# A Perceiver layer on one core: context and q, k, v weights loaded with two neighbouring features per partition

## The chip, the cores and the metric

The kernel runs on one core of one Trainium2 chip. The metric is the device time of one execution in microseconds, as the median of several runs. TensorE multiplies, VectorE (DVE), ScalarE (ACT) and GpSimd (POOL) work on tiles in SBUF and PSUM, and transfers are issued by SyncE (SP), ScalarE and GpSimd, each into a queue of its own; all of them are carried by the same 16 DMA engines.

## The reference

The layer takes x (2 samples of 256 tokens, 256 features) and a context of 4096 tokens a sample, of which the causal mask leaves the first 256 in use. It adds three parts in turn to x, each on a normalised x.

```python
x = x + cross_attention(layernorm(x), ctx, ctx)   # 16 heads of 16, causal, q, k, v and output with bias
x = x + attention(layernorm(x))                   # one head of 1024, causal
x = x + ffn(layernorm(x))                         # gated, ternary weights, activations rounded to 8 bits
# in the first part:
q = x_norm @ Wq.T + bq;  k = ctx @ Wk.T + bk;  v = ctx @ Wv.T + bv
```

All inputs are fp32. The three projections sum over 256 features, so any assignment of the features to two groups of 128 gives the same sum, if the weights and the activations use the same one.

## The kernel before

Everything is in SBUF once; the 512 tokens of both samples are four tiles of 128 tokens (T = 512, NT = 4), and the 256 features are two groups of 128 partitions (KT = 2). Each engine has one program written out by hand, with semaphores between them. The launch lays out transposed copies in HBM: ctx_t is 256 features by 512 tokens, and wq_t, wk_t, wv_t are 256 features by 256 columns. In the loads that the change touches, `(k p)` means that partition p holds the features p and 128 + p, so each partition gets two rows from places far apart in HBM: two runs of 1 KB for a weight, two of 2 KB for ctx.

**SP** issues the loads of x, bqk, wq, wv, then the second part's query and key weights (wsq and wsk, from the arguments w_q and w_k, 1 MB each, one run of 8 KB per partition). Then it moves k's and q's stacks: the kernel splits k and q into three bf16 parts each and copies these from SBUF to SBUF into stacks of 96 rows (`stack_k`, `stack_q`, L291 and L300), so that one matmul of bf16 gives the product in fp32 precision. SP has four of k's six transfers and seven of q's twelve, then wsv, wso, and later the remaining weights and the output. **ScalarE** issues wk, ctx and bvo, and later four transfers of q's stack. bvo is the two bias rows bv and bo, which are read from HBM by all 128 partitions (2 KB each). **GpSimd** makes constants, issues two transfers of k's stack and one of q's, then waits for bvo and adds bo to x (xbo, L384), and then works on the causal selections.

**TensorE** begins with matmuls on constants (L550), waits for ctx and wk, and runs the k projection (`project_k`, L561), the transposes of the normalised x (`xn_turn`, L553, four per sample), the q projection (`project_q`, L577), the v projection (L594) and the first pieces of a product of wsq and wsk (L603). Then it waits for k's stack and the first sample's q stack (`stacked(0)`), and runs the scores (`l1`, L627 and L631), whose maxima VectorE takes (L1028). From there the order of the work is fixed to the end. **VectorE** normalises x (L959 to L978), splits k (L994 to L998) and q (L1003 to L1009: a subtraction, a cast to bf16 and a second subtraction for each sample), and then waits for bvo to add bv to v (L1021). The cast of a sample (L1007) releases ScalarE's transfers of q's stack, the subtraction behind it (L1009) releases SP's third one (slot 5 of sample 0).

Of the kernel before, what the change touches and what calls it, by code (L numbers as in the profile page):

```python
# [24 lines left out]
P = 128  # L25
NB = 2
L = 256
D = 256
# [4 lines left out]
KT = D // P  # L33
# [4 lines left out]
QT = L // P  # L38
# [24 lines left out]
def perceiver_layer(nc, x, ctx_t, wq_t, wk_t, wv_t, wo_t, bqk, bvo, w_q, w_k, w_v, wo2_t, wg_t, wu_t, wd_t, out):  # L63
    with ExitStack() as ctx:
        def sb(name, shape, dt=F32):
            return ctx.enter_context(nc.sbuf_tensor(name, shape, dt))
# [5 lines left out]
        def view(region, at, shape, dt=F32):  # L72

            n = 1
            for d in shape:
                n *= d
            words = n // 2 if dt == BF16 else n
            flat = region[:, at:at + words]
            flat = flat.bitcast(dt) if dt != F32 else flat
            if len(shape) == 2:  # L80
                return flat.rearrange("p (a b) -> p a b", a=shape[0])
            if len(shape) == 3:
                return flat.rearrange("p (a b c) -> p a b c", a=shape[0], b=shape[1])
            return flat
# [4 lines left out]
        ctx_sb = view(in_region, NT * D, [KT, T])  # L89
# [3 lines left out]
        wq_sb, wk_sb = (view(wqk_x_region, i * KT * D, [KT, D]) for i in range(2))  # L93
        attn_t = view(wqk_x_region, 0, [NB, KT, L])
        xn3 = view(wqk_x_region, 0, [NT, D])
        wv_sb, wo_sb = (sb(n, [P, KT, D]) for n in ("wv_sb", "wo_sb"))
        bqk_sb = sb("bqk_sb", [P, 2, KT])
        bvo_sb = sb("bvo_sb", [P, 2, D])
# [16 lines left out]
        ident32 = sb("ident32", [P, P])  # L115
# [12 lines left out]
        xn = view(xn_region, 0, [NT, D])  # L128
# [58 lines left out]
        def bank(i, n=512):  # L187
            return ps[:, i, 0:n]
# [97 lines left out]
        def stack_k(eng, who):  # L286

            for s in K_QUEUE[who]:
                c = K_SLOTS[s]
                eng.wait_ge({"a": k_evac, "b": kb_done, "c": kc_done}[c], KT)  # L290
                eng.dma_start(k_stack[s:SLOT_ROWS:SLOTS, :, :], k_part[c]).then_inc(k_dma[who], 16)  # L291

        def stack_q(eng, who, b):
            for s in Q_QUEUE[b][who]:
                c = Q_SLOTS[s]
                if c == "a":
                    eng.wait_ge(q_evac, KT * (b + 1))
                else:
                    eng.wait_ge(qb_done if c == "b" else qc_done, b + 1)
                eng.dma_start(q_stack[s:SLOT_ROWS:SLOTS, b], q_part[c][:, b]).then_inc(q_dma[who][b], 16)  # L300
# [20 lines left out]
        @block.sync  # L321
        def _(sp):
            def load(name, dst, src):
                sp.dma_start(dst, src).then_inc(ld[name], 16)

            load("x", x_sb[:], x.rearrange("b (t p) d -> p (b t) d", p=P))
            load("bqk", bqk_sb[:], bqk.rearrange("p (a m) -> p a m", a=2))
            load("wq", wq_sb[:], wq_t.rearrange("(k p) n -> p k n", p=P))
            load("wv", wv_sb[:], wv_t.rearrange("(k p) n -> p k n", p=P))
            load("wsq", wsq_sb[:], w_q.rearrange("(p k) n -> p k n", p=P))  # L330
            load("wsk", wsk_sb[:], w_k.rearrange("(p k) n -> p k n", p=P))
            stack_k(sp, "sp")
            for b in range(NB):
                stack_q(sp, "sp", b)
            load("wsv", wsv_sb[:], w_v.rearrange("(p k) n -> p k n", p=P))
            load("wso", wso_sb[:], wo2_t.rearrange("(p k) n -> p k n", p=P))

            def stack_shift(b):
                sp.wait_ge(sht_evac, b + 1)
                sp.dma_start(q_stack[SLOT_ROWS:STACK, b], shift_t[:, b, :]).then_inc(shift_dma[b], 16)  # L340

            stack_shift(0)
            load("wo", wo_sb[:], wo_t.rearrange("(k p) n -> p k n", p=P))
            load("wg", wg_sb[:], wg_t.rearrange("(k p) n -> p k n", p=P))
            load("wu", wu_sb[:], wu_t.rearrange("(k p) n -> p k n", p=P))
            load("wd", wd_sb[:], wd_t.rearrange("(k p) n -> p k n", p=P))
            stack_shift(1)
            for r in range(NT):
                sp.wait_ge(o_done, r + 1)
                sp.dma_start(out[r // QT, (r % QT) * P:(r % QT + 1) * P, :], o_sb[:, r, :]).then_inc(o_dma, 16)  # L350
            sp.wait_ge(o_dma, 16 * NT)
# [52 lines left out]
        def _(act):  # L404
            def load(name, dst, src):
                act.dma_start(dst, src).then_inc(ld[name], 16)

            load("wk", wk_sb[:], wk_t.rearrange("(k p) n -> p k n", p=P))
            load("ctx", ctx_sb[:], ctx_t.rearrange("(k p) t -> p k t", p=P))
            load("bvo", bvo_sb[:], bvo.partition_broadcast(P))  # L410

            def fetch(function):

# [129 lines left out]
        def _(pe):  # L543
# [8 lines left out]
            def turn(dst, src, ident):  # L552
                return mm(dst, src, ident, start=True, stop=True, is_transpose=True)  # L553
# [10 lines left out]
            def xn_turn(b):  # L564
                pe.wait_ge(xn_done, QT * (b + 1))
                for k in range(KT):
                    for qt in range(QT):
                        last = turn(bank(b)[:, k * L + qt * P:k * L + (qt + 1) * P],
                                    xn[:, QT * b + qt, k * P:(k + 1) * P], ident32[:])
                last.then_inc(xt_done, 1)  # L570

            def project_q(b):
# [10 lines left out]
            project_k(0)  # L583
            project_k(1)
            xn_turn(0)
            xn_turn(1)
            pe.wait_ge(ld["wq"], 16)
            project_q(0)
# [745 lines left out]
```

## Time and profile before

| what | us |
|---|---|
| median of 3 runs | 114.12 (113.89 to 116.16) |
| the profiled execution's own time | 114.22 |
| its span, first to last instruction | 112.1 |
| TensorE busy | 93.9 (84% of the span) |
| VectorE busy | 82.8 (74%) |
| ScalarE busy | 40.7 (36%) |
| GpSimd busy | 31.1 (28%) |

The profiled execution took 2.1 us beside its span, before the first and after the last instruction. All start times in the rows below count from the span's start. Busy times of engines overlap, so they don't add up to the span; what sets the end is read from the chain of waits.

### The profile page before, as it was taken

The numbers are of one execution on the slowest core, as the hardware profiler recorded it, in microseconds if no ns is written. First come the engines' busy times: TensorE is split into PE (matmuls) and PEld (weight loads), VectorE is DVE, ScalarE is ACT, GpSimd is POOL, SyncE is SP. The second block draws the span as 40 slices with busy tenths as digits, with TensorE's granted clock in tenths as the row PEclk, the third lists the DMA queues.
The fourth block names the chain that finished last, engine by engine and source line by source line (L and its number), as shares of the span: only waits on it lengthen the run. The fifth ranks groups of instructions, "written<-read, shape, count | busy, mean of one in ns | idle before, by whom it ended". The sixth has DMA issues, their size and how long they took to land.

```text
span 112.1 us, 1703 instructions
## 1 busy us (share of the span) xinstructions
PE 93.9 (84%) x640; PEld 67.4 (60%) x640; DVE 82.8 (74%) x172; ACT 40.7 (36%) x80; POOL 31.1 (28%) x50
## 2 busy tenths in 40 slices
PE   1989899701999899999999989997879988757990
PEld 1973688500677488755688458885759622225980
DVE  0067959920469999949899767669966789999991
ACT  1302541000000106946764832305521974643450
POOL 7962077000000002737348850002020030044400
PEclk9999999995589999999999999999999999999999
DMA  3999999999991029991000000000000000000013
GB/s 40 347 250 408 417 251 232 233 207 233 305 403 50 0 76 341 420 357 49 0 0 6 3 0 0 6 0 0 0 0 0 0 0 0 0 0 0 6 56 131
DMA packets 7389, 13.52 MB, mean 121 GB/s; under 512 B 726, under 2 KB 5302, under 8 KB 6870
## 3 DMA queue, kind: packets, MB, share of 16 engines
q1 hardware_dynamic: 5910, 11.19, 31.7%
q10 hardware_dynamic: 1264, 1.57, 5.6%
q0 software_dynamic: 208, 0.66, 2.6%
q8 instruction: 5, 0.08, 0.3%
q14 instruction: 2, 0.02, 0.0%
HBM read 9.70 MB, written 0.52 MB: 91 GB/s over the span
## 4 chain that ended last, share of the span: by engine, by line
PE 55%; DMA 12%; DVE 12%; ACT 11%; issue 4%; POOL 3%; ACTq 1%
PE ps L603 9%; DMA q_region<-probs_region 7%; PE ps L553 6%; DMA in_region<-ctx_t 6%; PE ps L668 5%; DVE negmax L1028 5%; PE ps L684 5%; PE ps L631 3%; PE ps L561 3%; PE ps L714 3%; PE ps L827 3%; PE ps L732 3%; PE ps L627 3%; PE ps L790 3%; ACT probs_region L493 2%
## 5 line engine op out<-in xcount | busy, mean ns | idle before, releaser
L1028 DVE TENSOR_REDUCE negmax<-ps 128x4 f32<-128x1024 f32 (+1 forms) x12 | 14.1, 1219 | 8.0 <-PE ps L631 7.9
L392 POOL TENSOR_SCALAR_AFFINE_SELECT probs_region<-probs_region 128x256 f32<-128x256 f32 x16 | 8.4, 528 | 29.3 <-ACT probs_region L452 28.9
L627 PE MATMUL ps<-mask,ident 128*128 128x256 bf16 (+1 forms) x24 | 8.4, 349 | 5.9 <-DMA q_region<-probs_region 5.9
L452 ACT ACTIVATE probs_region<-ps 128x512 f32<-128x512 f32 x16 | 9.1, 598 | 8.5 <-PE ps L668 8.4
L376 POOL TENSOR_TENSOR rstd<-vareps,minus_half 128x2 f32<-128x2 f32 (+2 forms) x6 | 4.2, 709 | 25.2 <-DVE vareps L973 25.2
L603 PE MATMUL ps<-wqk_region 128*128 128x256 f32 x32 | 9.8, 403 | 0.0
L631 PE MATMUL ps<-k_region,q_region 96*128 96x128 bf16 (+1 forms) x64 | 9.6, 263 | 0.0
L790 PE MATMUL ps<-tern,xq_t 128*128 128x512 bf16 x32 | 8.1, 380 | 1.8 <-ACT probs_region L493 1.3
L603 PE MATMUL ps<-wvo_region 128*128 128x256 f32 x32 | 9.1, 391 | 0.0
L444 ACT ACTIVATE shift_t<-ps 48x256 bf16<-48x256 bf16 x2 | 0.7, 370 | 21.6 <-PE ps L553 21.6
L668 PE MATMUL ps<-q_region,k_region 99*128 99x256 bf16 (+1 forms) x64 | 8.5, 247 | 0.1
L631 PEld LDWEIGHTS ps<-k_region,q_region 96*128 96x128 bf16 x64 | 6.3, 108 | 2.4 <-issue 1.4
L627 PEld LDWEIGHTS ps<-mask,ident 128*128 128x128 bf16 x24 | 2.5, 103 | 7.6 <-issue 6.6
L550 PE MATMUL ps<-ones,ident 128*128 128x128 f32 x22 | 5.1, 428 | 2.3 <-POOL ident L365 2.3
L668 PEld LDWEIGHTS ps<-q_region,k_region 99*128 99x128 bf16 x64 | 4.8, 99 | 3.4 <-ACT probs_region L452 1.0
L790 PEld LDWEIGHTS ps<-tern,xq_t 128*128 128x128 bf16 x32 | 2.6, 97 | 6.1 <-issue 2.4
L392 POOL TENSOR_SCALAR_AFFINE_SELECT wqk_region<-wqk_region 128x512 f32<-128x512 f32 x8 | 5.2, 650 | 3.6 <-ACT wqk_region L452 3.6
L550 PEld LDWEIGHTS ps<-ones,ident 128*128 128x128 f32 x22 | 4.8, 331 | 2.3 <-POOL ident L365 2.3
L493 ACT ACTIVATE probs_region<-ps,gscale 128x512 f32<-128x512 f32 x8 | 5.1, 684 | 2.9 <-PE ps L790 2.9
L400 POOL TENSOR_SCALAR k_region<-probs_region,hqs 128x1024 f32<-128x1024 f32 x3 | 3.4, 1122 | 9.8 <-DVE hqs L1163 9.8
L603 PEld LDWEIGHTS ps<-wvo_region 128*128 128x128 f32 x32 | 5.3, 190 | 0.8 <-issue 0.4
L553 PE MATMUL ps<-ident,k_region 128*128 128x128 f32 x32 | 4.1, 277 | 1.9 <-POOL k_region L400 1.9
(138 smaller groups left out, 206.4 us busy)
## 6 DMA issues: line engine op xcount, KB each, us to landing
wqk_region<-w_q SPq DMA_DIRECT2D x1, 1024.0 KB, 9.8
wqk_region<-w_k SPq DMA_DIRECT2D x1, 1024.0 KB, 12.6
k_region<-probs_region SPq DMA_DIRECT2D x4, 256.0 KB, 5.8
wvo_region<-w_v SPq DMA_DIRECT2D x1, 1024.0 KB, 9.4
wvo_region<-wo_t SPq DMA_DIRECT2D x1, 1024.0 KB, 11.7
wg_sb<-wg_t SPq DMA_DIRECT2D x1, 1024.0 KB, 5.9
wu_sb<-wu_t SPq DMA_DIRECT2D x1, 1024.0 KB, 8.0
wd_sb<-wd_t SPq DMA_DIRECT2D x1, 1024.0 KB, 10.4
```

The costliest lines, as they stand in the source:

```text
L392: pool.affine_select(out=diag, in_=diag, compare_op=ALU.is_ge, fill=0.0, base=0, pattern=[[0, unit[2]], [1, P]], channel_multiplier=-1).th ...
L452: act.activation(l2_probs(b, L2_UNITS[n]), l2_bank(b, n, L2_UNITS[n]), ACT.Exp, scale=X_SCALE)\
L493: act.activation(silu[:, r, half * 512:(half + 1) * 512], bank(GATE_BANK[r] + half), ACT.Silu, scale=gscale[:, r:r + 1]).then_inc(silu_don ...
L550: mm(bank(i, P), ident32[:], ones32[:], start=True, stop=True)
L553: return mm(dst, src, ident, start=True, stop=True, is_transpose=True)
L603: last = mm(dst[:, m * D:(m + 1) * D], left[:, k, m * P:(m + 1) * P], right[:, k, :], start=(k == 0), stop=(k == JT - 1))
L627: mm(heads[:, :, nk - P:nk], ident16[:], mask16[:].unsqueeze(1).to_broadcast([P, half, P]), start=True, stop=False, skip_group_check=True)
L631: last = mm(heads[:, i, :], q_stack[0:SLOT_ROWS, b, h, qt * P:(qt + 1) * P], k_stack[0:SLOT_ROWS, h, b * L:b * L + nk], start=False, stop= ...
L668: last = mm(dst[:, i, :], k_stack[0:STACK, h0 + i, b * L + kt * P:b * L + (kt + 1) * P], q_stack[0:STACK, b, h0 + i, kt * P:L], start=True ...
L684: last = mm(dst[32 * j:32 * j + 32, kt * P:L], v_ext[:, QT * b + kt, h, :], rhs, start=(kt == 0), stop=(kt == QT - 1), tile_position=(0, 3 ...
L790: last = mm(bank(first + j), xq_t[:, r, k, :], wt[:, k, j * 512:(j + 1) * 512], start=(k == 0), stop=(k == KT - 1))
L1028: dve.tensor_reduce(negmax[:, b, qt, h0:h0 + nh], banks(l1_slot(n), 2).rearrange("p (h k) -> p h k", h=nh), AX, ALU.max, negate=True).then ...
```

## The change

The loads of wq, wv, wk and ctx take `(p k)` in place of `(k p)`: partition p now holds the features 2p and 2p + 1, which are neighbours in HBM, so each partition gets one run of 2 KB for a weight and one of 4 KB for ctx. To match, the transposes of the normalised x take every second column (`k:D:KT`), so that group k holds the features 2p + k. The projections' own code is the same. The load of bvo leaves ScalarE's queue, where it was third, and is issued by SP behind wsk (the argument `w_k`), ahead of k's and q's stacks. wo and the later weights are loaded as before.

```diff
             load("x", x_sb[:], x.rearrange("b (t p) d -> p (b t) d", p=P))
             load("bqk", bqk_sb[:], bqk.rearrange("p (a m) -> p a m", a=2))
-            load("wq", wq_sb[:], wq_t.rearrange("(k p) n -> p k n", p=P))
-            load("wv", wv_sb[:], wv_t.rearrange("(k p) n -> p k n", p=P))
+            load("wq", wq_sb[:], wq_t.rearrange("(p k) n -> p k n", p=P))
+            load("wv", wv_sb[:], wv_t.rearrange("(p k) n -> p k n", p=P))
             load("wsq", wsq_sb[:], w_q.rearrange("(p k) n -> p k n", p=P))
             load("wsk", wsk_sb[:], w_k.rearrange("(p k) n -> p k n", p=P))
+            load("bvo", bvo_sb[:], bvo.partition_broadcast(P))
             stack_k(sp, "sp")
...
-            load("wk", wk_sb[:], wk_t.rearrange("(k p) n -> p k n", p=P))
-            load("ctx", ctx_sb[:], ctx_t.rearrange("(k p) t -> p k t", p=P))
-            load("bvo", bvo_sb[:], bvo.partition_broadcast(P))
+            load("wk", wk_sb[:], wk_t.rearrange("(p k) n -> p k n", p=P))
+            load("ctx", ctx_sb[:], ctx_t.rearrange("(p k) t -> p k t", p=P))
...
                     last = turn(bank(b)[:, k * L + qt * P:k * L + (qt + 1) * P],
-                                xn[:, QT * b + qt, k * P:(k + 1) * P], ident32[:])
+                                xn[:, QT * b + qt, k:D:KT], ident32[:])
```

## Rows read from the trace of the kernel before

**Rows 1.** The page's forty slices of 2.8 us: granted clock, DMA share, throughput.

```profile
PEclk9999999995589999999999999999999999999999
DMA  3999999999991029991000000000000000000013
GB/s 40 347 250 408 417 251 232 233 207 233 305 403 50 0 76 341 420 357 49 0 0 6 3 0 0 6 0 0 0 0 0 0 0 0 0 0 0 6 56 131
```

**Rows 2.** The chain that ended last, in time: start, duration, what.

```profile
1.34 6.31 DMA in_region<-ctx_t
7.69 3.71 PE ps L561 x8
...
12.75 1.98 PE ps L577 x8
...
16.54 2.56 DVE probs_region L1007
19.12 0.64 ACTq L300
19.80 7.47 DMA q_region<-probs_region
...
31.88 5.78 DVE negmax L1028 x5
```

**Rows 3.** DMA issues: queue, operation, count, KB each, us from issue to landing.

```profile
in_region<-x SPq DMA_DIRECT2D x1, 512.0 KB, 4.9
bvo_sb<-bvo ACTq DMA_DIRECT2D x1, 256.0 KB, 7.7
wqk_region<-w_k SPq DMA_DIRECT2D x1, 1024.0 KB, 12.6
```

**Rows 4.** DMA throughput in forty slices of 0.25 us, from 2 to 12 us.

```profile
GB/s 152 111 127 135 229 352 377 389 385 366 378 335 412 377 385 393 356 266 246 262 168 160 188 135 221 299 356 344 463 487 356 418 393 328 459 459 459 393 426 328
```

**Rows 5.** Queues from 3.3 to 4.0 us (q1 SP, q10 ScalarE): packets, MB, share.

```profile
q1 hardware_dynamic: 139, 0.14, 57.3%
q10 hardware_dynamic: 120, 0.12, 49.3%
```

**Rows 6.** Queues from 5.3 to 5.7 us: ctx alone.

```profile
q10 hardware_dynamic: 75, 0.15, 103.9%
```

**Rows 7.** Queues from 7.7 to 8.2 us: bvo on q10, wq on q1.

```profile
q10 hardware_dynamic: 31, 0.06, 60.3%
q1 hardware_dynamic: 37, 0.04, 25.6%
```

**Rows 8.** DMA issues from 19.0 to 20.2 us: SP's third transfer of q.

```profile
q_region<-probs_region SPq DMA_DIRECT2D x1, 128.0 KB, 6.6
```

**Rows 9.** Timeline, several engines: start, duration, engine, line, what [idle before].

```profile
0.80 0.43 SPq L324 DMA_DIRECT2D in_region<-x  x1
1.88 0.49 ACTq L406 DMA_DIRECT2D bvo_sb<-bvo  x1
3.73 0.49 SPq L324 DMA_DIRECT2D wqk_region<-w_k  x1
9.02 1.38 DVE L978 TENSOR_SCALAR xn_region<-in_region,mv,rstd 128x256 f32<-128x256 f32 x4 [1.23 <-POOL rstd L376]
11.23 1.04 PE L553 MATMUL ps<-ident,xn_region 128*128 128x128 f32 x8
12.14 3.08 SPq L291 DMA_DIRECT2D k_region<-probs_region  x4
15.88 0.53 POOL L300 DMA_DIRECT2D q_region<-probs_region  x1 [0.74 <-ACT probs_region L428]
16.43 2.36 POOL L384 TENSOR_TENSOR xbo<-in_region,bvo_sb 128x1024 f32<-128x1024 f32 x1
19.84 0.55 SPq L300 DMA_DIRECT2D q_region<-probs_region  x1
20.63 0.43 DVE L1007 CAST probs_region<-probs_region 128x512 bf16<-128x512 f32 x1
27.51 0.58 PE L627 MATMUL ps<-mask,ident 128*128 128x512 bf16 x1 [5.88 <-DMA q_region<-probs_region]
```

## Prediction

> **What bounds the kernel now.** I read the page's forty slices first, then the chain of waits in order of time, then the landings, the DMA throughput of the first microseconds, and last the timeline around the instructions that the chain names. In the slices [rows 1] the reader is to see that the DMA engines are at nine tenths or more from 2.8 us to about 36 us: the start of the kernel is one long DMA phase. Its throughput is not constant, around 400 GB/s in the slices where the large weights come in and 207 to 251 GB/s in the five after 14 us, where the rows of the stacked k and q are moved from SBUF to SBUF. At the end of this phase stands the longest idle time of TensorE: its next matmul begins at 27.51 us after 5.88 us of waiting for a q_region transfer [rows 9]. In the chain [rows 2] follow one path to it: ctx landing at 7.65 us, eight matmuls of the k projection to 11.40, the q projection from 12.75, a VectorE cast at 16.54 that takes 2.56 us, ScalarE's issue of the b half of q's stack at 19.12 and 19.80, and 7.47 us until that lands at 27.27. From 31.88 the chain is VectorE's maxima and then TensorE in a fixed order to the end, with no load of this change in it. So the change is worth what it does to 27.27 us.
>
> Two rows explain that path. The cast takes 0.43 us when it comes a second time, at 20.63; the first one runs beside GpSimd's 2.36 us addition for xbo, begun at 16.43, and ends 0.31 us after that ends at 18.79 [rows 2, 9]. That addition needs bvo. And the transfers share engines by turns: with 1 KB packets on both queues, 139 and 120 packets went through in 0.7 us; later, with 2 KB of bvo on one and 1 KB of wq on the other, 31 and 37 in 0.5 us [rows 5, 7]. The counts stay near each other whatever the packets weigh.
>
> **Longer runs.** A 1 KB packet takes 0.493 x 0.7 us x 16 / 120 = 46 ns, a 2 KB packet 1.039 x 0.4 us x 16 / 75 = 89 ns [rows 5, 6]. Two short ones against one long one: 3 ns saved. The three weights are 768 KB, 24 long packets on each of 16 engines, so 0.08 us of engine time in all. For ctx at 4 KB there is no row; it can't be dearer than two of 2 KB, and at the 459 GB/s of the best slices of large packets [rows 4] it would be 143 ns in place of 177, times 8 per engine: 0 to 0.27 us. Together 0.1 to 0.35 us; the size of the run is not where the effect lies. The turns are. While x comes on SP's queue in 1 KB packets, ScalarE's queue now brings twice, then four times as much per turn. Today x has landed at 0.80 + 4.9 = 5.7 us and ctx at 7.65 [rows 2, 3, 9]. The bytes of x, wk and ctx (1.25 MB) are mostly in by 6.0 us, the sum of the first sixteen slices being 1.23 MB [rows 4]; the order in which they finish turns round. With 46 ns for x and about 170 ns for ctx in each turn, ctx's last data come at about 5.9 us, and ctx lands between 6.6 and 7.65 us; I take 6.9, 0.75 earlier. x finishes behind it and lands 0.4 to 1.2 us later; I take 0.8.
>
> The Trainium skill's page DMA: Bandwidth & Descriptors, in its section on queues, rings and completion order, says that each engine goes round its queues packet by packet. The near-equal counts above agree; an equal split by bytes would have left x where it is.
>
> What comes of it on the path: the k projection is 3.71 us behind ctx, so it ends at 10.65. The turns of xn begin today at 11.23, behind it, though xn was ready at 10.40 [rows 9]; x 0.8 later makes that 11.2. The first sample's two tiles are ready 0.7 us (half of 1.38) before that, so its turns run at 10.65 and the second's at 11.2 to 11.7, where today they end at 12.27. The q projection thus moves forward by 0.3 to 0.8 us; I take 0.5. The bias rows bqk, behind x, are needed by the copy after the first half of the k projection, about 9.5 us now, and stay covered; if x came over 1.3 us later, the gain would be gone and little more.
>
> **The strided turns.** The eight transposes now load their weights with every second fp32. They take 1.04 us [rows 9], half of it ahead of the first sample's projection. No strided load is in this trace. Bounds: nothing, or half speed, 0.5 us on the path and 1.0 us in all; a gain is excluded, since no element fewer is read. I take nothing, as the count of columns is the same. The Trainium skill's page SBUF — State Buffer says of cachelines that a step of up to four fp32 is free; by it the term is zero too, and no run here shows it yet.
>
> **The bias rows bvo, moved.** They leave ScalarE's queue, where their issue took 0.49 us at 1.88 and delayed nothing (its first copy waits for half the k projection), and come on SP's queue behind wsq and wsk, ahead of the k stacks. SP issues them at about 4.2 us and then waits until 12.14 for its first stack, so the 0.5 us of issue is hidden [rows 9]. VectorE's wait for them stands behind the second cast of 20.63 us. GpSimd's stands at 16.41, and behind it are only selections of exponentials, which come after the maxima of 31.88.
>
> On the engines they matter. A packet of bvo takes 0.603 x 0.5 us x 16 / 31 = 156 ns, against 89 for ctx's of the same size [rows 6, 7]; all 128 read the same 2 KB of HBM. In the eleven slices from 6.0 to 8.75 us 664 KB moved, 242 GB/s; at the 385 of the slices before it they would have taken 1.7 us, so 1.0 us is lost there [rows 4]. Taken out, with 0.7 us for its own bytes, the loads behind come 1.7 us earlier, wsk at 14.4 in place of 3.73 + 12.6 = 16.3 [rows 3, 9]. Put back behind wsk, with no other queue to fill in, bvo costs 8 x 89 ns = 0.7 us at least; at the rate seen, 62 packets a us, 2.1 us. So the stacks begin between 1.2 us earlier and 0.4 later. I take 1.5 us, near the upper end since its own row is the nearer one: about 0.3 earlier with the longer runs. bvo lands between 15.1 and 16.5 us; I take 15.9.
>
> That is just when GpSimd arrives: 16.43 - 0.5 = 15.9, and the cast is ready at 16.0. With bvo there first, xbo begins 0.1 us ahead of the cast as today, the cast waits as today, and ScalarE issues its part of q 0.5 us earlier, because the whole chain is.
>
> **The sum.** 27.27 - 0.5 = 26.8 us for the last transfer of the first sample's q; the other late one, SP's third, issued at 19.84 and landing 6.6 later at 26.4, stays below it [rows 8, 9]. From there all moves together: the granted clock is at half between about 25 and 31 us [rows 1], since the idle time stays near 6 us, and the first units of scores run at it before and after. Span 111.6, time 113.7 against this execution's 114.22, which is 0.1 above the median of 114.12. A measurement of this kernel tells about 2% (2.3 us) from no change; this is less.
>
> **Rivals.**
> First, the cast wins. If bvo lands after about 16.0 us, the cast begins before xbo and takes 0.43 us; ScalarE issues at 16.5 instead of 18.6, early enough to be out of the way. Then SP's third transfer is last. It waits for VectorE's subtraction behind the cast, which may now meet xbo: 16.5 + 2.36 + 0.69 = 19.5, landing at 26.1. That is 1.15 us off 27.27, time 113.1; against it, my middle for bvo's landing, with 0.1 us between the two cases. The Trainium skill's page SBUF — State Buffer, section on who interferes with whom, has it that whichever of GpSimd and a VectorE operation of two ports begins first holds the shared ports for its whole instruction; the cast that ended just behind xbo agrees, and by that rule the outcome hangs on the 0.1 us above.
> Second, slower: the broadcast holds up the stacks. Behind wsk all 16 engines read the same rows at once, and there is no other queue. If it then takes more than about 2.0 us, it costs more than its removal gave; at 3 us (375 ns a packet, where 156 was seen with some ten engines on it) the stacks begin 1.0 us later, the phase is saturated behind them, and the first scores begin about 0.8 us later: 115.0. For it: the packets' doubled time. Against: the 62 a us seen already would do.
> Third, the change does nothing, because ctx's rows are cut into pieces and x and ctx land as before: 114.1.
>
> **Chances.** Forecast 0.45, the cast wins 0.28, the slow broadcast 0.17, nothing 0.10. The range takes in the first rival with the loads' best case (0.6 us below it) and the second: 112.5 to 115.0. Faster by over 2%, below 111.84, would need the first rival and a stack phase over a microsecond shorter at once: 0.06. Slower by over 2%, above 116.4: 0.04.
>
> **What would show it.** In the profile after: x landing after 6 us and ctx before 7.2; the turns of L553 starting before 11.0, eight of them still 1.04 us without waits (a strided load that costs would show there); throughput no longer falling at 7 us, but a dip behind wsk; bvo landing near 16; the cast of L1007 long or short according to whether L384 began first; the first L627 at about 27.0. I am wrong if the first scores move by over a microsecond, or if they move and the end does not.

## The result, and the profile after

The changed kernel takes 110.84 us in the median (109.71 to 111.06, 4 runs) against 114.0 us before: a ratio of 0.971, interval 0.962 to 0.980. The forecast was 113.7 us, the range 112.5 to 115.0; the kernel is faster by more than the range allowed. The profiled execution took 111.0 us, its span 108.9 us, 3.2 less than before. Ratios here are formed over each kernel's executions within 1.5% of its fastest, so where the clock splits a kernel's executions into groups they can stand nearer to 1 than the medians do.

First the page's slices after, beside [rows 1]: granted clock, DMA share, throughput.

```profile
PEclk9999999997599999999999999999999999999999
DMA  2999999999950099950000000000000000000013
GB/s 35 332 420 421 361 267 245 230 232 297 418 214 3 11 301 420 377 165 5 0 6 0 3 0 0 6 0 0 0 0 0 0 0 0 0 0 0 6 68 125
```

The third slice, 5.4 to 8.2 us, has 420 GB/s where it had 250. The chain in time, beside [rows 2], shows where this arrives:

```profile
1.27 6.13 DMA in_region<-ctx_t
7.45 3.71 PE ps L561 x8
...
12.51 1.98 PE ps L577 x8
...
16.30 2.57 DVE probs_region L1007
18.88 0.63 ACTq L300
19.55 4.78 DMA q_region<-probs_region
...
29.83 4.63 DVE negmax L1028 x4
```

Up to ScalarE's issue everything is only 0.24 us earlier, the slow cast included. Then the transfer issued at 19.55 lands after 4.78 us instead of 7.47. The timeline, beside [rows 9], has the first scores 2.94 us earlier, at 24.57 instead of 27.51, and that is 2.94 of the 3.2 us of span:

```profile
10.99 1.11 PE L553 MATMUL ps<-ident,xn_region 128*128 128x128 f32 x8
...
15.64 0.53 POOL L300 DMA_DIRECT2D q_region<-probs_region  x1 [0.74 <-ACT probs_region L428]
...
16.19 2.36 POOL L385 TENSOR_TENSOR xbo<-in_region,bvo_sb 128x1024 f32<-128x1024 f32 x1
...
20.40 0.43 DVE L1007 CAST probs_region<-probs_region 128x512 bf16<-128x512 f32 x1
...
24.57 0.38 PE L627 MATMUL ps<-mask,ident 128*128 128x512 bf16 x1 [3.19 <-DMA q_region<-probs_region]
```

Now the loads. Landings, beside [rows 3], and the throughput from 2 to 12 us, beside [rows 4]:

```profile
wqk_region<-w_k SPq DMA_DIRECT2D x1, 1024.0 KB, 9.8
...
in_region<-x SPq DMA_DIRECT2D x1, 512.0 KB, 4.8
...
bvo_sb<-bvo SPq DMA_DIRECT2D x1, 256.0 KB, 9.9
```

```profile
GB/s 115 111 94 111 225 262 389 393 385 389 389 369 450 295 475 393 402 393 402 377 401 500 459 418 336 524 393 459 426 295 524 393 492 426 295 492 459 426 426 295
```

The fall to 135 to 266 GB/s between 6.25 and 8.25 us is gone, and wsk lands at 3.66 + 9.8 = 13.5 us instead of 16.3. bvo, behind it with only the stacks to follow, costs little more than its own bytes: from 12.5 to 13.1 us its packets took 0.926 x 0.6 us x 16 / 101 = 88 ns each at most (113 less the 12 small ones; one of the 101 is a longer packet of wsk), against 156 in [rows 7]. Eight of them on each engine are 0.7 us.

```profile
DMA packets 113, 0.21 MB, mean 355 GB/s; under 512 B 12, under 2 KB 12, under 8 KB 112
...
q1 hardware_dynamic: 113, 0.21, 92.6%
```

The rest of the 2.94 us is in the stack transfers. Each of the 16 DMA engines adds one to a load's semaphore when its share is in, so the trace has sixteen times for each load. For the last load ahead of the stacks the eighth of the sixteen came at 14.76 us before (wsk) and at 13.69 after (bvo). From there to the landing of the first sample's q the two traces give, in one row each (duration first, throughput last):

```profile
14.76:27.27 12.51, 6.86 (x32) 5.70 (x30) 7.22 (x10) 1.67 (x4) 3.28 (x3) 0.90 1.08 225
```

```profile
13.69:24.33 10.64, 7.69 (x36) 6.43 (x34) 7.58 (x11) 1.68 (x4) 4.11 (x4) 1.00 1.07 245
```

So 1.07 us comes from the earlier start. The other 1.87 us is the phase itself, and it can be divided in two ways. By bytes: 12.51 us x 225 GB/s = 2.81 MB before, 2.61 MB after. The 0.2 MB less are transfers of the second sample that no longer go ahead of the first sample's last one: the stretches hold 1195 and 960 packets of 1 KB, and the first sample's own on these two queues are 640. At 225 GB/s they are 0.9 us; the remaining 2.61 MB go at 245 instead of 225 GB/s (1.0 us). By engines: of the last sixteen of the 32 increments of ScalarE's two transfers, the eighth came at 25.62 us before and at 23.81 after, the last at 27.27 and 24.33. So 1.1 us is the last engine's distance from the middle one (1.65 instead of 0.52), and 0.7 us is a phase that was longer for the middle one too. In it single packets took longer before (1 KB packets on average 83 ns on SP's queue and 86 on ScalarE's, after 78 and 74); the traces don't show why. Where the distance comes from is in the sixteen times. The second column is the distance at the first load, x; the fifth is the distance at GpSimd's transfer of the first sample's q, in the middle of the stacks:

| kernel | x: first to last, apart | wsk: first to last of 16, us | wsk: apart | q on GpSimd's queue: apart | first scores, us | median, us |
|---|---|---|---|---|---|---|
| before | 1.02 | 14.25 to 16.31 | 2.06 | 2.22 | 27.51 | 114.0 |
| before, once more (e5) | 0.66 | 14.07 to 17.96 | 3.89 | 2.82 | 27.59 | 115.3 (1 run) |
| bvo read twice (e6) | 0.70 | 15.35 to 18.45 | 3.10 | 2.02 | 29.32 | 117.5 |
| bvo on SP ahead of wq (e10) | 0.70 | 14.29 to 15.84 | 1.55 | 1.71 | 26.19 | 113.7 |
| long runs only (e2) | 0.64 | 13.95 to 15.30 | 1.35 | 0.71 | 25.05 | 111.7 |
| bvo between wsq and wsk (e13) | 0.36 | 14.02 to 15.17 | 1.15 | 0.91 | 25.07 | 112.6 (1 run) |
| bvo as 128 copies (e4) | 0.96 | 13.57 to 14.60 | 1.03 | 0.30 | 24.61 | 110.6 |
| bvo moved only (e1) | 1.02 | 12.83 to 13.83 | 1.00 | 0.46 | 24.68 | 109.4 |
| after | 0.37 | 12.85 to 13.49 | 0.64 | 0.53 | 24.57 | 110.8 |
| after, once more (e12) | 1.36 | 12.54 to 13.89 | 1.35 | 0.36 | 24.94 | 111.2 |

The engines had come apart. In the first six rows, which are those with a fall of throughput, the distance grows by 0.7 to 3.2 us from x to wsk; in the last four by at most 0.3. The distance at wsk alone does not decide: in e12 the last increment was late from x on, and wsk's increments stand as far apart as e2's, but by the stacks the engines had closed up. In those four traces the DMA engines have a moment to spare between the loads and the stacks: counted from the packets' own times, in quarter microseconds between 12 and 17 us, the engines' busy share falls to 0.78 in after, 0.67 in e4, 0.60 in e1 and 0.26 in e12, all between 13 and 14 us. In the six above it stays at 0.90 or more. That this pause is what lets a late engine catch up is my reading, which no run tests alone. The scores wait for the last of the sixteen: before, it came 1.65 us behind the middle, and by then the others were already moving the second sample's transfers.

### The profile page after: what moved, and what is told of

The parts are those of the page before. It is cut to its first block, busy times and chain, and to the rows that moved or that the text cites. A ratio compares the mean times of both kernels' runs of the same rounds, so it can differ in the third digit from the quotient of the medians.

```text
span 108.9 us, 1702 instructions
## 1 busy us (share of the span) xinstructions
PE 92.9 (85%) x639; PEld 66.8 (61%) x640; DVE 82.9 (76%) x172; ACT 40.7 (37%) x80; POOL 31.1 (29%) x50
## 4 chain that ended last, share of the span: by engine, by line
PE 58%; DVE 11%; ACT 11%; DMA 10%; issue 4%; POOL 3%; ACTq 1%
PE ps L603 9%; PE ps L553 7%; PE ps L668 6%; DMA in_region<-ctx_t 6%; PE ps L684 5%; DMA q_region<-probs_region 4%; DVE negmax L1028 4%; PE ps L631 4%; PE ps L561 3%; PE ps L714 3%; PE ps L827 3%; PE ps L732 3%; PE ps L790 3%; PE ps L627 3%; ACT probs_region L493 2%
## 5 line engine op out<-in xcount | busy, mean ns | idle before, releaser
L1028 DVE TENSOR_REDUCE negmax<-ps 128x4 f32<-128x1024 f32 (+1 forms) x12 | 14.1, 1219 | 4.9 <-PE ps L631 4.9
L550 PE MATMUL ps<-ones,ident 128*128 128x128 f32 x22 | 4.2, 377 | 2.3 <-POOL ident L366 2.3
L959 DVE BATCH_NORM_STATS2 stats<-in_region 128x6 f32<-128x256 f32 x4 | 1.4, 414 | 5.6 <-DMA in_region<-x 5.6
L603 PEld LDWEIGHTS ps<-wqk_region 128*128 128x128 f32 x32 | 5.4, 199 | 0.3
## 6 DMA issues: line engine op xcount, KB each, us to landing
wd_sb<-wd_t SPq DMA_DIRECT2D x1, 1024.0 KB, 10.9
```

The lines of the kernel that those rows point to most:

```text
L603: last = mm(dst[:, m * D:(m + 1) * D], left[:, k, m * P:(m + 1) * P], right[:, k, :], start=(k == 0), stop=(k == JT - 1))
L1028: dve.tensor_reduce(negmax[:, b, qt, h0:h0 + nh], banks(l1_slot(n), 2).rearrange("p (h k) -> p h k", h=nh), AX, ALU.max, negate=True).then ...
```

## The experiments

**Which half of the change does it: e1 and e2.** e1 moves bvo and leaves the runs; e2 has the long runs and the strided turns, with bvo in its old place.

```diff
# e1, to the kernel before; e2 is the rest of the change without these lines
             load("wsk", wsk_sb[:], w_k.rearrange("(p k) n -> p k n", p=P))
+            load("bvo", bvo_sb[:], bvo.partition_broadcast(P))
...
-            load("bvo", bvo_sb[:], bvo.partition_broadcast(P))
```

> Only bvo moves behind wsk; the weights and ctx keep their two short runs per partition. Theory A (bvo beside wq was what slowed the loads and pulled the 16 engines out of step): wsk lands near 13.9 us instead of 16.3, the first scores begin near 24.9, time 111 to 111.7. Theory B (the run length did it): the loads land as before, scores near 27.5, time 113.5 to 114.2.

> Only the longer runs and the strided turns; bvo stays third in ScalarE's queue. Theory A: the throughput falls to some 160 to 200 GB/s around 7 us as before, wsk lands after 15.5 us, time 113.3 to 114. Theory B: no fall, wsk near 14, time 111 to 111.7.

e1: 109.42 us, ratio to before 0.964 (0.951 to 0.977). Its throughput from 2 to 12 us has no fall:

```profile
GB/s 123 98 74 184 250 332 377 373 377 385 391 372 387 410 385 356 397 365 361 361 344 414 475 426 315 463 459 393 492 295 459 492 360 492 295 459 492 393 459 328
```

The move alone gives all of it: the scores begin at 24.68 us, 0.11 after the whole change's. That its median is lower than the changed kernel's, and than the 111 to 111.7 expected, is the clock: three of its four executions kept it at full (109.32 to 109.49, the changed kernel's one 109.71), the fourth took 111.53. e2: 111.69 us, ratio 0.989 (0.967 to 1.010), which doesn't tell it from before; but its trace has the scores at 25.05 us, and only three slices below 300 GB/s from 5 us on where there were nine:

```profile
GB/s 20 4 16 184 307 197 242 381 397 381 381 395 408 381 459 459 377 385 361 385 393 360 303 180 213 188 418 426 467 377 492 459 426 360 459 393 524 393 426 426
```

So neither theory holds as it was put: the move is enough, and long runs without it also take away most of the disturbance, in the one trace that there is. The two don't add up. Why longer runs shorten the fall stays open.

**The slow cast: e3.** GpSimd waits for both casts of q before xbo.

```diff
             pool.wait_ge(ld["bvo"], 16)
+            pool.wait_ge(qb_done, NB)
```

> The changed kernel with GpSimd's addition xbo held until the second cast of q is done. If the slow cast is still on the path: it takes 0.43 us, ScalarE issues its part of q's stack near 16.8 instead of 18.9, the scores begin 0.4 to 1 us earlier, time 109.8 to 110.5. If the queues alone set the moment: the cast is short and the scores begin at 24.6 as in the changed kernel, time 110.8.

```profile
16.78 0.43 DVE L1008 CAST probs_region<-probs_region 128x512 bf16<-128x512 f32 x1
...
17.24 3.66 ACTq L300 DMA_DIRECT2D q_region<-probs_region  x4
...
24.59 0.38 PE L628 MATMUL ps<-mask,ident 128*128 128x512 bf16 x1 [2.73 <-DMA q_region<-probs_region]
```

The cast is short, ScalarE issues 1.64 us earlier than in the changed kernel, and the scores begin at 24.59, as they did at 24.57; the last of q's transfers that they need landed at 24.24 instead of 24.33. The second expectation held: the queues set the moment. The median, 110.15 us, lies within the spread of the changed kernel. The chain of waits named the cast because it follows the transfer that landed last back to its issue; that the queues were full all the way between is not in the chain.

**What makes bvo slow: e4, e5, e6.** e4 lays bvo out 128 times in HBM; e5 is the kernel before, unchanged; e6 reads bvo a second time into an unused tile, behind the first.

```diff
# e4
-            load("bvo", bvo_sb[:], bvo.partition_broadcast(P))
+            load("bvo", bvo_sb[:], bvo)
# e6
             load("bvo", bvo_sb[:], bvo.partition_broadcast(P))
+            act.dma_start(bvo_again[:], bvo.partition_broadcast(P)).then_inc(again, 16)
```

> The kernel before, with bvo laid out 128 times in HBM, so that each partition reads its own copy; queue and place as before. If all partitions reading the same 2 KB beside another queue is what slowed the packets: bvo's packets near 90 ns instead of 156, no fall of throughput at 7 us, time 111.5 to 112.5. If it is the place in the queue and the bytes there: packets slow as before, time 113.7 to 114.2.

> The kernel before once more, for a second trace of it. If bvo beside wq always does this: throughput falls below 250 GB/s between 6 and 9 us again, wsk lands after 15.5, the scores begin near 27.5. If the first trace was one unlucky execution: the loads land as in the changed kernel, the scores begin at 25.

> The kernel before with the same bias rows read a second time, into a tile that nobody uses, behind bvo in ScalarE's queue. Theory A (128 reads of the same rows beside another queue's loads cost by the packet, and pull the engines apart): the stretch of low throughput grows from about 2.5 to 4 us or more, wsk lands 1 to 2 us later than before, time 115 to 117. If only the extra 256 KB count: wsk 0.7 us later, time near 114.9.

e4, same bytes, same queue, same place: 110.58 us, ratio 0.972 (0.951 to 0.993), scores at 24.61, and no fall of throughput between 6 and 9 us:

```profile
GB/s 111 74 41 188 229 295 266 377 377 389 374 376 387 379 401 381 393 377 361 381 377 365 348 369 414 447 463 299 426 459 524 393 262 459 459 524 393 262 459 459
```

e6: 117.51 us, ratio 1.028 (1.012 to 1.044); its stretch below 300 GB/s is 3.5 us long instead of 2.25, somewhat less than the 4 that were expected:

```profile
GB/s 201 139 102 106 135 303 381 385 393 389 363 379 385 393 365 381 393 381 356 373 299 287 123 213 119 152 180 127 205 254 209 197 176 246 328 348 406 315 369 369
```

e5 has the fall again, shorter (four slices of 197 to 279 GB/s from 7.5 us), and the scores at 27.59, so the first trace was no accident. What costs in this place is that all partitions read the same 2 KB. In these three traces single packets also stick: the longest 8 KB packet of wsq took 0.99 us in the first trace, 2.05 in e5 and 1.67 in e6, against 0.37 at most in e1, e4 and after. The longest distances in the table, 2 to 3.9 us, are in these three. I take such a packet to be what leaves one engine that far behind; the traces don't tell which engine carried it. It isn't the only way to come apart: in e2, e10 and e13, which also have a fall, no such packet took over 0.39 us.

**But bvo behind wsk reads the same 2 KB and is fast: e10, e13, e14, e15.** Four other places for the same load: on SP ahead of wq, with short runs (e10); between wsq and wsk (e13); on ScalarE after its copies of q (e14); behind wsk as in the change, with wsv's 1 MB right behind it (e15).

```diff
# e10, on the kernel before, bvo taken from ScalarE
+            load("bvo", bvo_sb[:], bvo.partition_broadcast(P))
             load("wq", wq_sb[:], wq_t.rearrange("(k p) n -> p k n", p=P))
# e13, on the changed kernel, bvo taken from behind wsk
+            load("bvo", bvo_sb[:], bvo.partition_broadcast(P))
             load("wsk", wsk_sb[:], w_k.rearrange("(p k) n -> p k n", p=P))
# e14, on the changed kernel, bvo taken from SP
             q_copy(1)
+            load("bvo", bvo_sb[:], bvo.partition_broadcast(P))
# e15, on the changed kernel, wsv taken from behind the stacks
             load("bvo", bvo_sb[:], bvo.partition_broadcast(P))
+            load("wsv", wsv_sb[:], w_v.rearrange("(p k) n -> p k n", p=P))
```

> The kernel before, bvo on SP's queue ahead of wq, so that it runs beside ctx and wk of ScalarE's queue, earlier than in the kernel before. If bvo is slow wherever another queue's loads run beside it: throughput falls between 4 and 7 us, ctx lands later than 7.65, the engines come apart, time 113.5 to 115. If only its place beside wq or on ScalarE's queue made it slow: 111 to 111.7 as with bvo moved behind wsk.

> The changed kernel with bvo one place earlier, between wsq and wsk, on an otherwise empty machine of queues. If bvo is slow whenever reads of other HBM rows stand behind it in the queue: its stretch, from about 10 us, falls to 100 to 200 GB/s and wsk lands after 14 us, the engines apart. If it is slow only in the first 9 us or only beside another queue: some 84 ns a packet, 390 GB/s, wsk at 13.7 to 14.1, scores at 24.6.

> The changed kernel with wsv, 1 MB, moved from behind the stacks to right behind bvo. The stacks must wait 2.5 us for it, scores near 27, whatever bvo does. If reads of other rows behind bvo slow it: throughput falls to 100 to 200 GB/s at about 13 us for 1 us or more, and bvo lands at 15 us or later. If not: it stays at 390 GB/s and bvo lands near 14.1.

> The changed kernel with bvo issued by ScalarE behind its copies of q, at about 17 us, when the other queues carry only transfers from SBUF to SBUF. If another queue beside it is what slows it: 150 ns a packet or more, the scores later than 25.5. If reads of other HBM rows are what slows it: no slower than the stack packets beside it, the stacks begin 0.7 us earlier, the first cast takes 0.43 us, the scores begin at 23.8 to 24.5.

e10: 113.70 us, ratio 1.003 (0.994 to 1.012). The fall is there, seven slices of 98 to 246 GB/s from 6.25 us, but ctx beside it landed at 7.21 us, earlier than before and not later. Between 6.8 and 7.2 us only SP's queue moved anything, and that was bvo, at 0.846 x 0.4 us x 16 / 20 = 271 ns a packet:

```profile
q1 hardware_dynamic: 20, 0.04, 84.6%
```

So the theory that I had until then, another queue beside it, fell: bvo was alone and slower than ever. e13, with one load behind bvo and no other queue in use, at 10.2 to 10.9 us (two of the packets are small ones, so 177 ns each):

```profile
DMA packets 44, 0.09 MB, mean 123 GB/s; under 512 B 2, under 2 KB 2, under 8 KB 44
...
q1 hardware_dynamic: 44, 0.09, 66.3%
```

It is not the early time either, then. e15, one execution of 114.56 us, has bvo at the fast place with 1 MB put behind it; forty slices of 0.125 us from 11 to 16 us:

```profile
GB/s 197 590 393 262 655 197 590 393 262 655 197 262 328 393 262 213 66 98 197 115 344 688 229 590 344 393 524 262 590 393 328 524 262 655 328 459 524 131 721 262
```

It falls to 66 to 213 GB/s for 0.6 us from 12.9 us, where after had 88 ns a packet, and bvo's last engine comes at 14.50 instead of 14.12. The fall is shorter than the 1 us that I had put down, and bvo's landing is short of the 15 us; of the two expectations the measurement lies between. The scores at 27.36 are 2.8 us later, some 2.5 of them wsv's own. What e10, e13 and e15 share, against after and e1, is a load of other HBM rows queued behind the broadcast; in before and e2 such loads stand beside it, on SP's queue. I take it that reads of the next load are under way while the broadcast's packets are still being read, and that the two disturb each other; the runs show the condition, not the mechanism, and not why the fall is short in e2 and e15 and long in e10. e14 (scores at 25.20, one execution of 111.68 us) shows that another queue alone does not do it: beside stack transfers, from 20.5 to 21.5 us, bvo's packets took 0.706 x 1.0 us x 16 / 88 = 128 ns, no slower for their size than the stacks' own, and the first cast took 0.43 us. But the scores came later, not earlier. wsk's eighth increment was in at 12.95 us, 0.74 before bvo's in after, and yet the first packet of k's stack, whose transfer is issued at 11.96, started at 13.3; in the two half microseconds from 12.5 the engines' busy share was 0.16 and 0.42. The head start lay idle, and the 256 KB went into the full phase instead. So loads that end earlier than in the changed kernel gained nothing here.

**The half clock: e7, e8, e9, e11, e12, e16.** In the executions of the changed kernel (after and e12) with the clock at full throughout the span was 107.3 to 107.6 us, in those with one stretch at half clock 108.7 to 109.5. e7 fills TensorE's idle time with 11 small matmuls on constants, e8 is the same on e1; e9 has 4 wide ones and e3's wait, e11 the same with short runs, e16 has 3, e12 is the changed kernel itself.

```diff
             pe.wait_ge(xt_evac, NB)
+            keep_warm(11, 0)                                   # e7, e8
+            for _ in range(4):                                 # e9, e11; range(3) in e16
+                mm(bank(0), ident32[:], ctx_sb[:, 0, :], start=True, stop=True)
             stacked(0)
```

> The changed kernel with 11 further matmuls on constants in the idle time of TensorE ahead of the first scores. If the idle time's half clock costs the changed kernel 1.3 us in the executions that have it: the clock stays at full in all executions, spans 107.3 to 107.6, time 109.5 to 109.8. If not: 110.8 as before the addition, or later by what the matmuls overrun.

> Only bvo moved, runs short, with the same 11 further matmuls. With the clock full in all executions here and in the run beside it, the difference between the two is the run length's own: by my sum of packet times 0.1 to 0.35 us slower than with long runs; if the strided turns cost 0.07 us and the runs give nothing, the same or 0.1 us faster; time 109.4 to 109.9.

> The changed kernel with xbo held until the second cast, and 4 matmuls of 512 columns on constants in TensorE's idle time (8 instructions in place of the earlier 22). If the 22 instructions brought a fetch of code forward into the stack transfers and that cost the gain: the 16 KB fetch starts after 26 us, the scores begin at 24.2 to 24.7, the clock is full, spans 106.9 to 107.4, time 109.0 to 109.5. If filling the idle time itself delays the scores: they begin near 25.8 again, time 110.5.

> Short runs, bvo behind wsk, xbo held, 4 wide matmuls. Beside the same with long runs it shows the run length alone, with the clock full in both: 0.1 to 0.35 us slower by my packet sum; if ctx's landing is what the runs move (7.41 against 7.65), 0.2 us slower; if the runs give nothing, the same within 0.1.

> The changed kernel once more, on the same chip as the three beside it: 109.7 to 111.1, in two groups by whether the clock fell in the idle time (full clock 109.7, one half-clock stretch 111.0).

> The changed kernel with xbo held and 3 wide matmuls in the idle time instead of 4, which ended at 24.99 where the stacks had landed at 24.0. They should end at 24.1, the scores begin at 24.1 to 24.3, clock full, spans 106.2 to 106.8, time 108.3 to 108.9. If the clock falls again with less to do: 110.3.

e7 kept the clock at full in all four executions and won little, 110.54 us: the scores began at 25.84 though TensorE was done at 24.12.

```profile
21.50 2.62 PE L550 MATMUL ps<-ones,ident 128*128 128x128 f32 x22
25.84 0.38 PE L627 MATMUL ps<-mask,ident 128*128 128x512 bf16 x1 [1.72 <-DMA q_region<-probs_region]
```

In e7's transfers from 21.6 to 22.9 us stands a guest, one packet on the queue of instruction fetches; in after the same fetch begins at 29.06 us, behind the stacks:

```profile
q8 instruction: 1, 0.02, 6.1%
```

16 KB on one engine is 0.061 x 1.3 us x 16 = 1.27 us, and the last of the sixteen is 1.27 us later (25.60 against 24.33), while the next to last was in at 24.42. So one late engine is enough to move the scores. The 22 added instructions had brought the fetch forward. e8 is worse off: the same delay, the scores at 25.92, and the clock falls in six of its ten executions, 112.32 us. The question of the run length it could therefore not settle. e9 with 8 added instructions has the fetch at 28.68 us and takes 109.35 us, 108.67 to 109.57, against 111.19 for the changed kernel beside it (e12, 109.44 to 111.53). Its matmuls ran over, to 24.99 us, and the scores began at 24.82; three instead of four (e16, scores at 24.53) give 109.40, no different, where 108.3 to 108.9 was expected. e9's clock was at 0.998 or more throughout, which is the gain: the two executions of e12 that kept theirs at full took 109.44 and 109.58. e11, with short runs, takes 109.67 us (108.97 to 110.00); the 0.3 us to e9 is what I expected of the runs, but the executions of the two overlap, and in the traces e11's scores begin earlier (24.29 against 24.82), so it stays open.

## Why the prediction was wrong

**Right.** What bounds the start (the transfers, ending in TensorE's wait for q_region); that the loads behind bvo's old place would come forward, and for the middle engine by how much: 1.7 us was forecast, wsk's eighth increment came 1.72 us earlier (13.04 instead of 14.76), its last 2.8 (the forecast's 14.4 us for wsk is 0.2 less than its own 16.3 - 1.7); that xbo goes ahead of the cast as before (16.19 and 16.30). That the effect does not lie in the run length holds beside the move (e1), but not without it: e2 has the scores 2.5 us earlier.

**The step that failed: the sum, 27.27 - 0.5 = 26.8.** It took the 7.47 us between ScalarE's issue and the landing as given and moved the landing with the issue. The issue moved by 0.25 us; the 7.47 became 4.78. I had called the phase saturated and then treated its end as a matter of the chain that leads to an issue. e3 shows the contrary, in the changed kernel: 1.6 us earlier in the issue gave nothing. The gain had to be sought in the queues.

**What the queues gave.** The term for bvo was sized wrong: 1.5 us for its new place, near 156 ns a packet, because that row was of bvo itself. It took 88 ns, the lower bound of 0.7 us. The row was of bvo in company, and the 1.0 us lost around it was a cost of that company. That is the 1.07 us of earlier start where I had 0.3. bvo landed at 14.1 us, not 15.9.

**What I didn't see at all** is the larger part, 1.87 us of a shorter phase. Of these, 1.1 us is that the disturbance leaves single engines behind and that the scores wait for the last one; the landings that I read give only the last of the sixteen increments, and wsk's sixteen, over 2.06 us, were in the trace. The other 0.7 us, the longer phase of the middle engine, goes with it in these traces, but its cause stays open.

**The clock** I had as unchanged, since the idle time would stay near 6 us. It fell to 3.19 us, and the half clock lasted from 26.05 to 29.46 us instead of 24.67 to 31.50; one of the four executions had none and a span 1.1 to 1.3 us shorter. The 0.3 us of span beyond the 2.94 may lie there; no run separates it.

**The q chain** moved 0.24 us, not 0.5. x was not starved: it landed 0.2 us earlier, not 0.8 later, and ctx 0.24 earlier, not 0.75. The turn-by-turn reading was not at fault: from 3.3 to 4.0 us in the trace after, 84 packets of 2 KB on ScalarE's queue went with 76 of 1 KB on SP's. It had no bearing on ctx, since between wk and ctx ScalarE's queue was empty, and x had the engines to itself: from 4.3 to 4.7 us,

```profile
q1 hardware_dynamic: 153, 0.16, 110.0%
q10 hardware_dynamic: 7, 0.00, 1.0%
```

**The strided turns** I had put at nothing. They cost: a weight load takes 209 ns instead of 140 (e1 and e11, without the step, have 140 too), where the Trainium skill (SBUF — State Buffer, on cachelines) lets a step of four fp32 go free; here the measurement decides. Most of that is covered by the matmuls, and the eight take 1.11 us instead of 1.04.

```profile
L553 PEld LDWEIGHTS ps<-ident,xn_region x8: 140/140/143, 10.8 to 11.9; 128*128 128x128 f32 x8
```

```profile
L553 PEld LDWEIGHTS ps<-ident,xn_region x8: 196/209/209, 10.6 to 11.7; 128*128 128x128 f32 x8
```

**The rivals.** The cast did not win, and would have changed nothing (e3). The slow broadcast behind wsk did not come; nothing that reads HBM stands behind it there until the stacks are through, and with wsv behind it (e15) it begins to.

## What to carry to other kernels

A saturated stretch of transfers is judged by what its queues carry and by its slowest engine, and the chain's last issue was no lever on it here; look at the sixteen increments of a load before taking its landing for the whole. A small broadcast from HBM belongs where no other load is queued with or behind it, ideally in a gap of the queue, or as copies in HBM. Filling TensorE's idle time kept its clock in all 18 executions with six or eight added instructions (e9, e11, e16; the fetch of code stayed at 28.4 to 29.0 us); with 22 the fetch came at 21.5 to 21.6 (e7, e8) and took the gain back.

## What I had not expected of the hardware

Reading one 2 KB row from all partitions took between 88 and 271 ns a packet in variants of the same kernel, by its place among the loads, and with it on another queue single 8 KB packets took up to 2.05 us (e5). One 16 KB instruction fetch held a DMA engine for 1.27 us and with it everything that waited for all sixteen.
